# Pairwise interaction tower: the transposes of a group of fields stand two items earlier

### Which function is being tuned?

```python
e = jnp.stack([tbl_0[ids[:, 0]], tbl_1[ids[:, 1]], ...], axis=1)   # 2048 x 32 x 64
p, q = e[:, row], e[:, col]                                        # 496 pairs
z = jnp.einsum('bni,oni,bno->bn', p, kernel, q)
h = jnp.concatenate([z, dense_ctx], axis=1)
h = jnp.maximum(h @ W_top1 + b_top1, 0.0)                          # 512 wide
h = jnp.maximum(h @ W_top2 + b_top2, 0.0)                          # 256 wide
y = h @ W_top3
```

### What was edited?

Each entry of FOUR_AT is two smaller, so from the second chunk on a group is transposed behind an item with g % 4 == 0, which has no visit. ScalarE's two activations of the group and VectorE's x_lo move along by two items: x_lo now stands behind the product of an item with g % 4 == 2. The visits to the sums and the first chunk's places stay.

```diff
-FOUR_AT = (-10, -6, -2, 2, 10, 18, 30, 42)
+FOUR_AT = (-12, -8, -4, 0, 8, 16, 28, 40)
 FIRST_FOUR_AT = (-1, -1, 3, 7, 14, 22, 30, 42)
```

### Where does the old version spend its time?

One profiled execution on the slowest core, in us unless ns is written; L12 is line 12 of the kernel. 1 busy time (PEld: TensorE's weight loads), 2 busy tenths in 40 slices (PEclk: granted clock), 3 DMA queues, 4 the chain that ended last, 5 costly groups with the idle time before them and its releaser, 6 DMA issues.

```text
span 816.9 us, 19729 instructions
## 1 busy us (share of the span) xinstructions
PE 763.7 (93%) x8752; PEld 521.4 (64%) x8752; DVE 672.1 (82%) x623; ACT 133.2 (16%) x209; POOL 499.0 (61%) x518
## 2 busy tenths in 40 slices
PE   0368999999999999999999999999999999998997
PEld 0246666666766667666666666666666666666885
DVE  4678888899898999989989898998989899894312
ACT  4501002100111011010110111002010110123542
POOL 7777777777777767775777577766777572000000
PEclk9979999999999999999999999999999999999999
DMA  8511111112111111111111111111111110252000
GB/s 287 177 25 28 42 27 27 41 28 42 29 41 27 40 23 41 28 42 21 41 27 40 23 39 28 40 27 23 41 28 40 22 40 11 58 191 65 1 0 1
DMA packets 30861, 36.83 MB, mean 45 GB/s; under 512 B 13364, under 2 KB 17972, under 8 KB 30776
## 3 DMA queue, kind: packets, MB, share of 16 engines
q0 software_dynamic: 16384, 16.81, 10.5%
q1 hardware_dynamic: 14392, 18.76, 7.2%
HBM read 31.33 MB, written 4.33 MB: 44 GB/s over the span
## 4 chain that ended last, share of the span: by engine, by line
PE 90%; DVE 4%; POOL 2%; issue 2%; DMA 1%; ACT 1%; DVEq 0%
PE t_ps L341 49%; PE z_ps L352 28%; PE x_ps L323 5%; POOL landing L306 2%; DVE product L525 2%; PE t_ps L378 2%; PE t_ps L379 2%; PE t_ps L380 2%; PE t_ps L393 1%; PE t_ps L392 1%; PE t_ps L394 1%; DMA landing<-tbl,ids_sb 1%; DVE k_lo L496 1%; ACT xt L423 0%; DVE x_lo L502 0%
## 5 line engine op out<-in xcount | busy, mean ns | idle before, releaser
L525 DVE TENSOR_TENSOR product<-t_ps,xt 128x1024 f32<-128x1024 f32 x512 | 593.1, 1215 | 65.4 <-PE t_ps L341 63.7
L306 POOL DMA_INDIRECT landing<-tbl,ids_sb x512 | 498.3, 973 | 180.2 <-issue 154.2
L341 PE MATMUL t_ps<-x_hi,k_hi 64*128 64x256 f32 x2048 | 318.3, 307 | 14.9 <-DVE x_lo L502 12.5
L341 PE MATMUL t_ps<-x_hi,k_lo 64*128 64x256 f32 x2048 | 291.5, 280 | 0.0
L341 PE MATMUL t_ps<-x_lo,k_hi 64*128 64x256 f32 x2048 | 291.0, 280 | 0.0
L341 PEld LDWEIGHTS t_ps<-x_hi,k_hi 64*128 64x128 f32 x2048 | 196.3, 187 | 96.7 <-issue 48.2
L352 PE MATMUL z_ps<-product,selector 128*32 128x512 f32 x2048 | 247.5, 600 | 2.1 <-DVE product L525 2.1
L341 PEld LDWEIGHTS t_ps<-x_hi,k_lo 64*128 64x128 f32 x2048 | 197.1, 188 | 0.0
L341 PEld LDWEIGHTS t_ps<-x_lo,k_hi 64*128 64x128 f32 x2048 | 197.0, 188 | 0.0
L423 ACT ACTIVATE xt<-x_ps 128x512 f32<-128x512 f32 x64 | 38.3, 599 | 569.1 <-PE x_ps L323 558.9
L352 PEld LDWEIGHTS z_ps<-product,selector 128*32 128x32 f32 x2048 | 53.5, 109 | 96.9 <-issue 41.0
(11 more groups left out here) (29 smaller groups left out, 157.0 us busy)
## 6 DMA issues: line engine op xcount, KB each, us to landing
k_raw<-kern SPq DMA_DIRECT2D x16, 512.0 KB, 5.0
landing<-tbl,ids_sb POOLq DMA_INDIRECT x512
z_scratch<-z_stage SPq DMA_DIRECT2D x16, 256.0 KB
z_raw<-z_scratch SPq DMA_DIRECT2D x4, 1024.0 KB, 10.3
z_scratch<-dense_t SPq DMA_DIRECT2D x64, 2.0 KB
w_raw<-w SPq DMA_DIRECT2D x1, 1024.0 KB, 5.7
w_raw<-w SPq DMA_DIRECT2D x1, 512.0 KB, 6.5
ids_sb<-ids SPq DMA_DIRECT2D x1, 224.0 KB, 8.0
```

The lines of the kernel that those rows point to most:

```text
L306: pool.indirect_dma_start(out=landing[:, n % LANDING, t, a, :], out_offset=None, in_=tables[f][:, :], in_offset=bass.IndirectOffsetOnAxis( ...
L341: last = pe.matmul(t_ps[:, g % T_SLOTS, group, half, :], k[(2 * j + half) // K_STEPS][rows, (2 * j + half) % K_STEPS, :], x[rows, (c * FOU ...
L525: dve.tensor_tensor(out, t, x, op=ALU.mult).then_inc(products_done, 1)
```

### How fast was the old version?

| what | value |
|---|---|
| time, median of 3 runs | 819.25 us (818.66 to 819.87) |
| profiled execution, its own time | 818.65 us |
| its span in the profile | 816.9 us |
| TensorE matmul busy | 763.7 us (93%) |
| VectorE busy | 672.1 us (82%) |
| GpSimd busy (gathers) | 499.0 us (61%) |
| ScalarE busy | 133.2 us (16%) |
| TensorE's granted clock over the span | 0.992 |

### Faster or slower?

The kernel needs nearly the same time, 0.45% more.

The changed kernel takes 822.87 us (median of 4 runs) against 818.95 us before (median of 4): 1.0045 times as long, with an interval of 1.0026 to 1.0065. It is slower by 3.9 us.

The account below looks back on a forecast made before the run. The prediction took TensorE, not VectorE, to bound the kernel around the change. From 819.25 us it took off 2 us for x_lo and added 5 us for the chunk-boundary wait: 822 us, within 816 to 827.

Parts of the forecast that it names:

- The forecast's new wait: At each chunk boundary, the third group's x_hi must wait for item 63 and holds up VectorE at x_lo; 5 us.
- The size of the stall: At each of 7 chunk boundaries: 1.3 us on VectorE, 0.7 us of it reaching TensorE, 5 us in all.
- That 0.7 of the 1.3 would arrive: At each chunk boundary, 0.7 us of VectorE's estimated 1.3 us delay reaches TensorE.
- I take these to cancel.: On TensorE, splitting the four items once more and filling part of the fourth item's 0.15 us slot wait cancel out.
- The 0.15 us of idle time that the forecast read off: On TensorE, the fourth item's wait for its slot, which the moved transposes would partly fill; 0.15 us.
- the 2 us that the forecast gave for x_lo: x_lo moves into periods with transposes; five such places in each of 7 chunks give back 2 us.
- the 0.06 us of the forecast: Cost of x_lo in a period without transposes: two periods take 10.78 us where they should take 10.72.
- +5, 0 and -2: Whole-kernel terms in us: wait at chunk boundaries +5, split against slot wait 0, x_lo moved -2.
- The forecast's rival: Transposes fill the fourth item's slot wait entirely, 56 times 0.15 us, giving 814 us; chance of faster 0.19.
- What bounds the stretch: Around the change, TensorE, not VectorE, bounds a group of four items: 5.07 us visit to visit, transposes adding 0.58.

### Why was the prediction right in its direction and size, and which step missed?

The forecast was 822 us, slower, in a range of 816 to 827; the kernel takes 822.87 us, 3.9 us more than before. (Below, a period is the time from one visit to the sums to the next, and product 63 is what VectorE makes of item 63, a chunk's last.)

**The main cause was foreseen, and the runs show it.** The forecast's new wait was that of x_hi for its slot at the boundary of two chunks. x_hi has three slots. Moved two items earlier, the third group of each chunk comes to its slot before the previous chunk's item 63, the slot's last reader, has been contracted. ScalarE waits 3.8 us, and VectorE, whose order has that group's x_lo in front of product 63, stands still for 1.7 us, at all 7 boundaries between chunks. With a fourth slot and everything else as changed (product one slot fewer), the kernel took 817.47 us, 0.9991 of before (0.9982 to 1.0001). With only that one group put back it took 818.39 us, ratio 1.0000. With x_hi as late as ever, but x_lo behind product 63, it took 818.81 us, ratio 1.0008 (0.9999 to 1.0018). So most of the loss needs both: the late slot, and VectorE waiting in front of work that was ready. Of 0.69 us a chunk, 0.12 stay with x_lo behind product 63, as the next group's transposes wait for x_hi too.

The Trainium skill states in "PSUM — Partial Sum Buffer", section "Engine vs sequencer instructions", that VectorE's and ScalarE's queues are strict FIFO. The traces agree: x_lo's wait of 1.70 us stood in front of product 63, and with x_lo one place later in the order the product ran first, at no wait for x_hi.

**The size of the stall was right.** Forecast were 1.3 us on VectorE, of which 0.7 us a chunk were to reach TensorE. The period from one visit to the next around the third group's x_lo took 6.93 us instead of 5.69, that is 1.24 more, and with the shorter period behind it 0.69 were lost, that is 4.8 us over seven chunks (forecast 5). That 0.7 of the 1.3 would arrive was an estimate without a reason given, and that it fits is in part luck. What makes the difference is mainly the next group's transposes: 0.58 us of TensorE work that falls into the held-up stretch. With the third group alone moved early and all others as before, those transposes lie behind the next visit; a chunk then lost 1.31 us, and the kernel took 826.93 us against 818.38.

**The step that missed: "I take these to cancel."** The forecast set the cost of splitting the four items once more against the wait of the fourth item for its slot of t_ps, which the transposes were to fill, and put the two together at nothing. They don't cancel. In the trace before, where neither transposes nor an x_lo come between, the fourth item starts like this:

```profile
400.62 0.28 PE L341 MATMUL t_ps<-x_lo,k_hi 64*128 64x256 f32 x2
400.79 0.39 PE L341 MATMUL t_ps<-x_hi,k_hi 64*128 64x256 f32 x2
401.01 0.28 PE L341 MATMUL t_ps<-x_hi,k_lo 64*128 64x256 f32 x2
```

Its first row starts 0.17 us behind the one before it, and its second row 0.22 us later, where rows of the items otherwise follow each other after 0.12: together 0.15 us. After the change the fourth item of such a period follows after 0.12, so its wait is filled entirely. (The 0.15 us of idle time that the forecast read off stood in front of an item that an x_lo had held up besides; the sum happens to be the same.) But the transposes start 0.21 us behind the item before them, and the second row behind them again 0.22 us behind the first: together 0.19 us. What is left is 0.04 us for each group. VectorE's periods say the same: with a group they took 5.65 us before (431.24 to 436.89) and 5.69 after. For 56 groups that is about 2 us.

This ate the 2 us that the forecast gave for x_lo. Those did come: before, two periods with one x_lo in them and no transposes took 10.18 us (421.06 to 431.24), where two undisturbed ones take 10.12 (5.06 each in the trace after), which leaves the 0.06 us of the forecast. With the stall removed by the fourth slot, a chunk took 85.97 us against 86.01 before, so both together are worth next to nothing. The terms are about +4.8 for the stall, +2 for the split and -2 for x_lo, where the forecast had +5, 0 and -2. That 822 us still came out so near is in part luck: the forecast started from 819.25 us, the median of three runs, and 25 later runs of the kernel before gave 818.38.

The forecast's rival, 814 us if the transposes filled the slot's wait entirely, was wrong in its price: the wait was filled, and the split cost more than that.

**What bounds the stretch was read rightly.** VectorE's idle time in front of products fell from 65.4 to 55.0 us without any gain. The 0.44 to 0.47 us that it still idles behind each visit are there because TensorE takes 5.05 or 5.06 us for four items and a visit, and 5.69 with transposes. That bound is TensorE's chain, which neither kernel shortens.

What stays open: the 0.04 us of the split and the 0.06 us of an x_lo were read from the traces; no run isolated one from the other. In the run times a term of 2 us can't be told apart, as the interval of the measured difference reaches from 2.1 to 5.3 us.

### What carries over to other kernels?

Before moving a stage earlier in a software pipeline, check for each buffer that it writes which reader must be done first, at every place of the loop and above all at the seams between chunks: here seven of eight groups could move at no loss, and the one whose slot was still being read cost 3.9 us. A wait on an engine that is off the path becomes costly where an in-order engine has ready work queued behind it, so put such a step behind the ready work or give its buffer one more slot (818.81 and 817.47 us here, against 822.87). Idle time of an engine that isn't the bound is no reserve to be won: look at what the period between two visits is made of on the engine that sets it.

### What did the runs show of the hardware that was not expected?

Transposes between two items have a small price beyond their own time. The last row of matmuls of an item is followed by the next item's first one after 0.12 us where nothing stands between (the starts of successive rows in TensorE's timeline after), by the transposes after 0.21 us, and behind the transposes the second row of matmuls starts 0.22 us behind the first instead of 0.12. The 0.22 us is not peculiar to transposes: before the change it also stood behind the first row of an item that had waited 0.17 us for its slot, with the same tiles on both sides. "TensorEngine Tiling (Array Packing)" of the Trainium skill, section "Key Properties", states that a change of tiling mode drains TensorE; the items use tiles of 64 rows and the transposes 128, and the gap of 0.21 us agrees with it, though no run here kept the tiling and moved only the position.

The product of item 63 started 1.24 us behind the start of the late x_hi both in the changed kernel and with the third group alone moved early. It cost 0.69 us a chunk with 0.58 us of other TensorE work inside the stretch, and 1.31 us without it.
